# GpSimd's products no longer wait for VectorE's next product in a selective-scan kernel on eight cores

### What does this kernel compute?

```
def step(h, inp):
    dt_t, b_t, c_t, u_t = inp
    a_bar = jnp.exp(dt_t[..., None] * A[None, :, None, :])
    h = a_bar * h + (dt_t * u_t)[..., None] * b_t[:, :, None, :]
    y_t = jnp.einsum('bhds,bhs->bhd', h, c_t)
    return (h, y_t)
...
s = _L0_attn_ref(xn, ...)
g = _silu(_L0_ffn_ref(xn, L0_ffn_weight, L0_ffn_bias))
x = x + s * g
```

### Which lines change?

One of the waits of GpSimd's product goes; the waits for the scan and for the buffer stay.

```diff
     def g_m(g, c, j):
-        J = c * NJ + j
-        k, ti = j // 3, j % NT
+        J, ti = c * NJ + j, j % NT
         g.wait_ge(s["scan"], J + 1)
-        if j % 3 == 0 and k + 1 < 128:
-            g.wait_ge(s["w"], c * 128 + k + 2)
         if J >= 4:
             g.wait_ge(s["ymm"], J - 3)
         g.tensor_tensor(out=sl(mb, (J % 4) * TN, TN),
```

### Where does the old version spend its time?

How to read it: one execution, slowest core, us unless ns; L and a number is a source line. 1 busy time by engine, 2 the same in 40 slices (tenths; PEclk the granted TensorE clock), 3 DMA queues, 4 the chain that set the end, 5 groups by cost and what they waited for, 6 DMA issues and landing times.

```text
span 6080.3 us, 50532 instructions; the slowest of 8 cores (6034.5 to 6080.3 us)
## 1 busy us (share of the span) xinstructions
PE 3004.3 (49%) x9936; PEld 1071.5 (18%) x9936; DVE 5123.2 (84%) x3161; ACT 2767.4 (46%) x4009; POOL 3427.6 (56%) x1660
## 2 busy tenths in 40 slices
PE   0155345453336646535365656535355656533388
PEld 0121112110002212112121212212121212100033
DVE  0126999999989999999979999999979999999933
ACT  0364566654434333456554444466653333343322
POOL 3003666667766666666556666666646666677700
PEclk9966567565556767657577768757577777755599
DMA  7654344331134334334444334334344333311155
GB/s 102 93 106 116 76 83 102 75 93 48 49 75 99 108 104 96 99 73 107 75 120 99 101 111 96 105 77 109 74 124 95 101 111 94 98 48 49 41 167 168
DMA packets 300015, 571.96 MB, mean 94 GB/s; under 512 B 59520, under 2 KB 116992, under 8 KB 299072
## 3 DMA queue, kind: packets, MB, share of 16 engines
q1 hardware_dynamic: 298432, 551.96, 37.2%
q0 software_dynamic: 1280, 16.78, 2.6%
HBM read 502.57 MB, written 99.63 MB: 99 GB/s over the span
## 4 chain that ended last, share of the span: by engine, by line
DVE 42%; issue 19%; PE 12%; ACT 10%; DMA 9%; another core or an unknown queue 3%; POOL 3%; SPq 1%; DVEq 1%; ACTq 0%; POOLq 0%
DVE hb L1142 31%; DVE wb L1125 7%; ACT pa L905 4%; PE pg L614 3%; PE pg L601 3%; POOL mb L1246 3%; DMA dur<-g_du 2%; DMA wst<-g_op 2%; PE pg L555 2%; PE pg L542 1%; PE pg L625 1%; PE pg L572 1%; ACT cy L911 1%; DMA g_xn<-fa 1%
## 5 line engine op out<-in xcount | busy, mean ns | idle before, releaser
L1246 POOL TENSOR_TENSOR mb<-hb,bcl 128x1024 bf16<-128x1024 f32 x1536 | 3288.1, 2144 | 2310.7 <-DVE wb L1125 1831.0
L905 ACT ACTIVATE pa<-dtr,cols 128x1024 f32<-128x1024 f32 x1536 | 1714.4, 1116 | 2462.9 <-DVE hb L1142 2438.4
L638 PE MATMUL py<-mb,sel 128*128 128x512 bf16 x3072 | 1211.3, 510 | 1694.2 <-POOL mb L1246 1415.3
L1142 DVE TENSOR_TENSOR_SCAN hb<-pa,cy,wb 128x1024 f32<-128x1024 f32 x768 | 1755.6, 2329 | 0.7 <-DVE wb L1125 0.4
L1142 DVE TENSOR_TENSOR_SCAN hb<-pa,wb 128x1024 f32<-128x1024 f32 x768 | 1706.6, 2267 | 6.8 <-ACT cy L911 4.0
L1125 DVE TENSOR_TENSOR wb<-dur,bcl 128x3072 bf16<-128x3072 bf16 x512 | 961.8, 1878 | 72.2 <-DMA dur<-g_du 72.2
L638 PEld LDWEIGHTS py<-mb,sel 128*128 128x128 bf16 x3072 | 282.8, 109 | 2516.0 <-issue 2401.8
L601 PE MATMUL pg<-ba,wst 128*128 128x512 bf16 x2048 | 590.5, 453 | 230.2 <-DVE fa L1077 221.0
L555 PE MATMUL pg<-ba,wst 128*128 128x512 bf16 x1280 | 350.0, 428 | 119.1 <-ACT fa L851 61.8
L614 PE MATMUL pg<-ba,wst 128*128 128x512 bf16 x1024 | 311.5, 472 | 175.7 <-DVE fa L1091 170.2
L601 PEld LDWEIGHTS pg<-ba,wst 128*128 128x128 bf16 x2048 | 224.2, 112 | 595.6 <-issue 462.0
(11 more groups left out here) (95 smaller groups left out, 2335.0 us busy)
## 6 DMA issues: line engine op xcount, KB each, us to landing
dtr<-g_dt SPq DMA_DIRECT2D x256, 512.0 KB
dur<-g_du SPq DMA_DIRECT2D x256, 256.0 KB
wst<-g_gu SPq DMA_DIRECT2D x128, 512.0 KB, 9.0
wst<-g_dn SPq DMA_DIRECT2D x64, 512.0 KB, 3.9
wst<-g_bcw SPq DMA_DIRECT2D x96, 256.0 KB, 3.9
fa<-x SPq DMA_DIRECT2D x32, 512.0 KB, 9.0
g_xn<-fa SPq DMA_DIRECT2D x32, 512.0 KB, 12.5
wst<-g_pw SPq DMA_DIRECT2D x64, 256.0 KB, 8.8
```

The source lines that it names most:

```text
L638: i = t.matmul(out=sl(py, hf * 512, 512), lhsT=sl(sel, d8 * 128, 128), rhs=sl(mb, (J % 4) * TN + hf * 512, 512), start=first, stop=last, s ...
L905: a.activation(out=sl(pa, (J % 2) * TN, TN), in_=sl(dtr, (dd % 2) * TN, TN), func=AF.Exp, scale=col(C_A + ti)).then_inc(s["exp"], 1)
L1142: v.tensor_tensor_scan(out=sl(hb, (J % 3) * TN, TN), data0=sl(pa, (J % 2) * TN, TN), data1=sl(wb, (g % 2) * 3072 + (j % 3) * TN, TN), init ...
L1246: g.tensor_tensor(out=sl(mb, (J % 4) * TN, TN), in0=sl(hb, (J % 3) * TN, TN), in1=sl(bcl, ((c % 2) * 12 + 6 + ti) * TN, TN), op=ALU.mult). ...
```

### How long did it take before?

| What | us |
|---|---|
| Time, median of 3 (6078.63 to 6109.08) | 6097.59 |
| Profiled execution, its own time | 6081.84 |
| Span of its slowest core | 6080.3 |
| VectorE busy | 5123.2 (84%) |
| GpSimd busy | 3427.6 (56%) |
| Scans L1142, two forms of 768 | 1755.6 and 1706.6 |
| w products L1125, 512 of 1878 ns | 961.8 |
| m products L1246, 1536 of 2144 ns | 3288.1 |
| GpSimd idle ahead of m, of it until a w ended | 2310.7, 1831.0 |

### Did it help?

Change in run time: +2.2%.

The kernel after the change takes 6229.64 us (median of 4, 6224.76 to 6243.83) beside 6090.8 us before (median of 4 in the same comparison, 6078.63 to 6109.08). The ratio is 1.0225, with a 95% interval of 1.0193 to 1.0256: slower by 139 us.

A forecast was written before the change was run, and what follows sets the result against it. The prediction took VectorE to bound the scan loop. To the time before it added about 130 us (120 slots at 1.1 us), less some 20 us for earlier matmuls: 6210 us, range 6070 to 6450.

The forecast's parts named there:

- VectorE bounds the loop, so GpSimd's idle time is off the path: In the scan loop VectorE runs scans and w without a gap; removing GpSimd's 1831 us of waiting shortens nothing by itself.
- In plain rounds m gets ready just after w has taken over: Scan loop, plain round: m of tile 3k is ready near 2551.6, when w has already taken over; little should change.
- In slots with background work marked for them (taps, dt and du, last products of the output) m slips in and holds VectorE: 120 slots in the loop's 6 fronts and 6 outputs: m holds VectorE, put at 1.1 us each, about 130 us.
- only these marked slots were counted: In the loop, a cost was put only on 120 slots, 12 per front and 8 per output, about 130 us.
- Some 20 us given back by earlier matmuls: TensorE's matmuls come earlier, which takes some 20 us off the about 130 us that the slots cost.

### Why was the prediction right?

The change made the kernel slower by 139 us because GpSimd's product m and VectorE's products of two SBUF tiles (the input w of the scans above all) exclude each other for a whole instruction, and without the wait m takes its turn first where VectorE has background work between scan 3k and scan 3k+1. Of 508 such slots 152 hold background work; m came ahead of w in 125 of these, and the 152 together lost 141.6 us in the trace. With the wait put back in the 152 alone the kernel took 6090.18 us, ratio to before 1.0002 (0.9974 to 1.0029). The time predicted was 6210 us, the time measured 6229.64. The direction and the mechanism held; the parts of the sum did not all hold.

- *VectorE bounds the loop, so GpSimd's idle time is off the path.* Right. GpSimd no longer idles 1831 us for w, and with the wait left out in the 356 plain rounds alone (three scans and a w, no background work in the slot) the kernel took that same 6090.18 us.
- *In plain rounds m gets ready just after w has taken over.* Right: these slots take 643.4 us in sum after and 644.9 before. m now waits inside its own instruction. The margin read from the rows was only some 0.1 us (the m ahead ended at 2551.47, this one would be ready near 2551.6), and it held in 349 of 356.
- *In slots with background work marked for them (taps, dt and du, last products of the output) m slips in and holds VectorE.* Right in kind, too large in size. Predicted: 120 slots at 1.1 us, about 130 us. There are 101 (45 of the fronts, since several steps often fall into one slot, 48 of the outputs, and 8 of weight preparation that the sum left out), and they lose 78.8 us, 0.78 us each. The taps lost 1.85 us in each of 18 slots (four taps took 4.58 us instead of 2.71). The 27 slots with dt and du lost 0.76 us each: their products grew by 35.4 us, but VectorE's idle time ahead of L1039 fell by 22.1. The 48 slots with the last products lost 0.47 us each: m came ahead of w in only 21 of them, and other m products had held VectorE there before too (L1107 then took 1303 ns on average, with a shortest of 661). With the wait back in the 51 other background slots, which leaves these exposed, the kernel took 6166.48 us, ratio 1.0145 (1.0081 to 1.0208).
- *The step that failed: only these marked slots were counted.* Another 51 slots hold only other work, not marked for them, which reads one operand from PSUM and kept its time beside m (L1056 took 736 ns, 737 before). But it delays w until m is ready and running, and then w waits: one w took 3.37 us instead of 1.74. This cost 62.8 us. With the wait back in the marked slots, which leaves these 51 exposed, the kernel took 6149.15 us, ratio 1.0105 (1.0072 to 1.0138). With no wait at all, but w issued ahead of the unmarked work in these 51 slots, w's sum went from 1027.9 us back to 966.7 (961.8 before), and the kernel took 6195.0 us, ratio 1.0167 (1.0117 to 1.0217).
- *Some 20 us given back by earlier matmuls.* Not seen as a gain of its own: marked and unmarked slots add up to 141.6 us, the spans differ by 142.9. So the total was near by luck: marked slots set some 50 us too high and 63 us of unmarked ones left out largely offset each other, and the 20 us taken off are most of what then lacked.

The Trainium skill, page "SBUF — State Buffer", section "Who interferes with whom", says that a VectorE instruction with two SBUF inputs contends with a GpSimd instruction that reads SBUF, that one with at most one SBUF input outside the two-port modes does not, and that the order of issue decides who is held up. The traces agree: w of two SBUF tiles went from 1.74 to 3.37 us behind an m, while L1077 with a PSUM operand kept 668 ns (669 before) and the scans 2328 ns (2329 before). L989, with one SBUF input, went from 753 to 1070 ns; whether it runs in a two-port mode no run here shows.

L1107 and L1113, the last products, run one behind the other, and L1107 became 11.3 us shorter in sum while L1113 became 31.5 us longer: the wait moved from the first to the second. L1107 took over 1.6 us 27 times of 64 before and 9 times after, L1113 20 times before and 39 after.

### What carries over to other kernels?

A wait that looks like pure idle time on an engine with slack can be an arrangement of turns: ask what the freed instruction will run beside, and whether the two exclude each other, as m did here with VectorE's products of two SBUF tiles. Then look not only at the operations that it will meet first, but at what they delay: work that is harmless by itself can push the vulnerable instruction behind the other engine's turn. The wait can be dropped where the vulnerable instruction goes first anyway, here the plain rounds, and it buys nothing there.

### What did the runs show of the hardware?

- m and a VectorE product of two SBUF tiles take turns by whole instructions: behind an m that ran 2.12 us, w ended 1.61 or 1.62 us after m's end in 48 of 51 slots, where a w alone takes 1.74.
- VectorE did not keep its turn through a row of back-to-back products: in all 18 slots with taps a waiting m came in between two of them, at 1.85 us a slot.
- An instruction that is held up is recorded as busy. GpSimd's m products rose from 3288.1 to 3802.0 us (mean 2144 to 2479 ns) with the same work, and with the wait left out only in the plain rounds they stood at 3744.0 us while the kernel's time did not change. A larger busy share is no sign here of more work.
- A VectorE instruction with one SBUF tensor was held up too: L989, a product with a column, took 753 ns before and 1070 after, 8 times of 8.
